# Routed expert stage of a fused graph-attention and mixture-of-experts layer: output product two units behind, two more banks, biases from the table on chip

## The chip, the cores and the metric

The kernel runs on one core of one Trainium2 chip. The metric is the device time of one execution in microseconds; lower is better. The core's engines work side by side and are tied together by semaphores: TensorE (PE; its weight loads are listed as PEld), VectorE (DVE), ScalarE (ACT), GpSimd (POOL) and SyncE (SP), which here only issues DMAs. In the profile a small q behind an engine's name means its sequencer, the part that waits, branches, computes addresses and issues DMAs.

## What is computed

The input x is 128 groups of 128 tokens with 128 features. First comes attention with a mask (adj) over each group's 128 tokens, with 8 heads, then a feed-forward layer with one shared expert and, for each token, 2 of 8 private experts. The part that the change touches, cut down:

```python
shared = gelu(x @ W1s + b1s) @ W2s + b2s
rw = jax.nn.softmax(x @ Wr, axis=-1)
topw, topi = jax.lax.top_k(rw, K)              # K = 2 of E = 8
...
h = gelu(jnp.einsum('bsd,edf->bsef', x, W1p) + b1p)     # D = 128 -> F = 512
priv = jnp.einsum('bsef,efd->bsed', h, W2p) + b2p       # F = 512 -> D = 128
routed = jnp.einsum('bsed,bse->bsd', priv, mask)
x = x + shared + routed
```

## The kernel before, in words

The kernel runs in phases: attention, routing, the shared expert (`shared_phase`, L1049), the routed experts (`routed_phase`, L1279) and a last phase that adds each token's two routed results with their weights and writes the output. Before the routed phase each token's normalised row was written to a table in DRAM (`slots_dram`), once for each of its two experts, in a region for each expert. The routed phase works through NU = 80 units. Units 0 to 55 are whole ones (WHOLE = 56) of 512 rows, units 56 to 79 are half ones of 256 rows; each unit belongs to one expert, whose number stands in a small table (`unit_expert`) that is filled at run time, so every engine that needs the expert reads it from there (`value_load`) and forms addresses with a register.

Each product is made of three float16 products, of a high and a low half of each operand, which add up in PSUM. A unit u goes through these steps:

1. SyncE (`load`, L1330) waits until the result of unit u-6 was read (LEAD = 6), reads the unit's first row, and issues a transposing DMA of the rows into one of eight buffers (L1334), a DMA of their pair numbers (L1335), and, after a second reading of a table, a DMA of the expert's biases (L1339).
2. TensorE (`Ffn.hidden`, L992) computes the first product in four chunks of 128 hidden features, 12 matmuls of 512 columns, into the four banks Z. Chunk c waits until the gelu of chunk c of the unit before was done.
3. ScalarE (`Ffn.activate`, L1015) waits for the biases, then takes gelu of each chunk from Z into `hid` (L1030), which has one buffer for each chunk, and for chunks 0 and 1 also writes the high half (L1021) into `h16`, which has two buffers for units. The first high half of a unit waits until the output product of two units before has ended.
4. VectorE (`Ffn.lows`, L1036) writes the high half of chunks 2 and 3 (L1043) and the low half of all four (L1045).
5. TensorE (`Ffn.output`, L1002) computes the output product, 48 matmuls of 128 columns (L1010), into one of two banks Y, when all four low halves are there and the result of two units before was read from that bank.
6. VectorE (`keep_y`, L1390) adds the expert's second bias and writes the result into one of two buffers (L1395), when the sends out of that buffer have landed.
7. GpSimd (`send`, L1345) takes an own small instruction as a turn (L988) and issues four indirect DMAs (two for a half unit) that scatter the rows into `pairs_dram` (L1350).

The order on each engine is written out by hand, and no engine overtakes: TensorE does hidden(u), then output(u-1); VectorE lows(u), then keep_y(u-1); ScalarE activate(u). `octets` (L1308) writes the first eight units out, loops over the other whole units eight at a time, writes the first eight half units out, and loops over the rest. `hidden`, `output`, `activate` and `lows` serve the shared phase too, whose units are all whole and whose order is the same (L1154 on). The banks B6 and B7 are used only by the routing phase before it.

The lines that set the order on TensorE:

```python
def unit(u, n, w, w1):
    pe.wait_ge(turned[n], turns(u, n, NIN) + 16)
    f.hidden(pe, u, expert(u), n, w)
    if not early(u, 1):
        f.output(pe, u - 1, expert(u - 1), 1 - n % 2, w1)
```

## Time and profile before

| | us |
|---|---|
| median of 3 runs | 1531.09 |
| lowest, highest | 1530.17, 1539.72 |
| profiled execution | 1531.45 |
| its span, first to last instruction | 1529.6 |
| TensorE busy in the span (78%) | 1191.2 |
| VectorE (70%) | 1066.5 |
| GpSimd (62%) | 941.3 |
| ScalarE (54%) | 822.4 |

The profile is of one execution. "Busy" leaves out what the sequencers do. The number behind an arrow is idle time of the engine before an instruction, put down to what ended it; "issue" means that nothing which the profile shows ended it, "remote" that the releaser wasn't found. Ends of matmuls are modelled. The mean granted clock of TensorE is 0.934 of its full 2.4 GHz, the lower level being 1.2 GHz.

### The profile page before, as it was taken

To read this page: it belongs to the slowest core of one execution; us is meant where nothing else is said; L and a number is where in the kernel's file an instruction comes from. 1 tells how busy PE (TensorE), PEld (TensorE's weight loads), DVE (VectorE), ACT (ScalarE), POOL (GpSimd) and SP (SyncE) were. 2 spreads that over 40 slices of the span, in tenths; PEclk is the share of its full clock that TensorE was granted. 3 is DMA by queue.
4 is the path that set the end of the run, shared out by engine and by line. 5 is a ranking of instruction groups with operands and counts; after the bars stand their busy time and mean duration, and the time that the engine had idled before them with its cause. 6 is when DMAs were issued, how large, how long until landed. Compare 5 with 4: busy or idle time off the path is not lost. (4 is left out here: it accounts for less than half of the span.)

```text
span 1529.6 us, 39763 instructions
## 1 busy us (share of the span) xinstructions
PE 1191.2 (78%) x12484; PEld 809.9 (53%) x12485; DVE 1066.5 (70%) x2519; ACT 822.4 (54%) x1416; POOL 941.3 (62%) x1009
## 2 busy tenths in 40 slices
PE   2999999999999999618889978778787887787500
PEld 1566666666666666415565645455455554555400
DVE  2788888888888888646677756555555555555498
ACT  1676666666666666406566745444444455455300
POOL 4357888888888887576566626565555556655400
PEclk9999999999999999959999999999999899999955
DMA  2113333333333322133454324343333333223199
GB/s 74 36 36 83 85 85 84 83 84 83 83 86 83 83 80 60 51 115 94 123 144 126 104 56 85 71 71 67 67 64 66 67 69 78 57 49 53 32 345 312
DMA packets 268092, 136.59 MB, mean 89 GB/s; under 512 B 170310, under 2 KB 246252, under 8 KB 268026
## 3 DMA queue, kind: packets, MB, share of 16 engines
q1 hardware_dynamic: 234490, 93.55, 25.3%
q0 software_dynamic: 16896, 33.86, 7.2%
q10 hardware_dynamic: 16640, 8.39, 1.8%
q8 instruction: 31, 0.51, 0.2%
q14 instruction: 35, 0.29, 0.1%
HBM read 47.95 MB, written 54.04 MB: 67 GB/s over the span
## 5 line engine op out<-in xcount | busy, mean ns | idle before, releaser
L1045 DVE SCALAR_TENSOR_TENSOR h<-hid,h 128x512 f16<-128x512 f32 (+1 forms) x448 | 285.6, 642 | 165.8 <-ACT h L1021 132.1
L1010 PE MATMUL Y<-w,h 128*128 (+1 forms) x4800 | 322.5, 222 | 89.5 <-issue 69.3
L1010 PEld LDWEIGHTS Y<-w,h 128*128 128x128 f16 x4800 | 287.4, 99 | 143.5 <-issue 116.6
L1350 POOL DMA_INDIRECT pairs_dram<-x_rows x272 | 283.0, 1041 | 99.0 <-issue 99.0
L1030 ACT ACTIVATE hid<-Z,x_rows 128x512 f32<-128x512 f32 (+1 forms) x320 | 186.6, 612 | 240.2 <-PE Z L998 196.2
L998 PE MATMUL Z<-x_rows,w 128*128 128x512 f16 (+1 forms) x960 | 217.4, 371 | 33.5 <-issue 21.2
L479 DVE TENSOR_REDUCE smax<-S 128x8 f32<-128x1024 f32 x128 | 155.5, 1215 | 34.1 <-PE S L724 27.0
L1021 ACT ACTIVATE h<-hid 128x512 f16<-128x512 f32 (+1 forms) x256 | 151.0, 590 | 50.2 <-PE Z L998 16.1
L1144 POOL DMA_INDIRECT slots_dram<-x_rows,pair_slot x128 | 127.3, 995 | 78.6 <-PE Z L998 48.7
L482 DVE TENSOR_TENSOR probs<-S,smax 128x1024 f32<-128x1024 f32 x128 | 156.8, 1225 | 14.4
L998 PEld LDWEIGHTS Z<-x_rows,w 128*128 x960 | 88.2, 103 | 138.0 <-issue 83.0
L621 ACT ACTIVATE probs<-probs 128x1024 f32<-128x1024 f32 x128 | 135.3, 1057 | 32.2 <-DVE probs L482 31.9
L366 POOL DMA_INDIRECT slots_dram<-x_rows,pair_slot x116 | 120.9, 1042 | 28.1 <-issue 27.9
L1395 DVE SCALAR_TENSOR_TENSOR x_rows<-Y,logits 128x512 f32<-128x512 f32 (+1 forms) x80 | 48.9, 612 | 116.0 <-remote 67.8
L721 PE MATMUL S<-KT,QT 32*128 32x256 f32 x1024 | 93.2, 433 | 31.6 <-DVE probs L482 29.4
L1030 ACT ACTIVATE hid<-Z,biases 128x512 f32<-128x512 f32 x128 | 86.1, 674 | 56.0 <-PE Z L998 49.1
L998 PE MATMUL Z<-xTu,w 128*128 128x512 f16 x384 | 96.1, 391 | 21.1 <-PEq L1494 10.5
L988 POOL TENSOR_TENSOR turn_pool<-turn_pool 128x1 f32<-128x1 f32 x80 | 19.3, 241 | 148.4 <-DVE x_rows L1395 147.3
L613 ACT ACTIVATE pT<-PT 128x512 f32<-128x512 f32 x127 | 75.7, 596 | 42.7 <-PE PT L735 36.5
L617 ACT ACTIVATE pT<-PT 128x512 f32<-128x512 f32 x127 | 75.4, 594 | 38.0 <-PE PT L748 37.6
L748 PE MATMUL PT<-ident,probs 128*128 128x128 f32 x508 | 79.1, 279 | 8.9 <-ACT pT L613 5.8
L1043 DVE TENSOR_SCALAR h<-hid 128x512 f16<-128x512 f32 (+1 forms) x192 | 80.1, 417 | 4.8 <-issue 4.4
(195 smaller groups left out, 1915.6 us busy)
## 6 DMA issues: line engine op xcount, KB each, us to landing
y_pairs<-pairs_dram SPq DMA_DIRECT2D x32, 512.0 KB, 5.9
x_res<-in_x_dram SPq DMA_DIRECT2D x32, 256.0 KB, 3.5
adj<-in_adj_dram SPq DMA_DIRECT2D x32, 256.0 KB, 3.2
xT_dram<-xT SPq DMA_DIRECT2D x32, 256.0 KB
xTu<-xT_dram SPq DMA_DIRECT2D x32, 256.0 KB
out_dram<-x_res ACTq DMA_DIRECT2D x16, 512.0 KB, 8.1
x_rows<-x SPq DMA_DIRECT2D x30, 256.0 KB
pairs_dram<-x_rows POOLq DMA_INDIRECT x272
```

The costliest lines, as they stand in the source:

```text
L366: pool.indirect_dma_start(slots_dram, bass.IndirectOffsetOnAxis(ap=rt.pair_slot[:, g * GT + j, 0:1], axis=0), row_words[:, g * GT + j, :], ...
L479: dve.tensor_reduce(smax[:].rearrange("p (r e) -> p r e", e=2), S_heads, AX_X, ALU.max).then_inc(s["max_done"], 1)
L482: dve.tensor_tensor(probs[:, b].rearrange("p (r e) k -> p r e k", e=2), S_heads, smax[:].rearrange("p (r e) -> p r e", e=2).unsqueeze(3).t ...
L621: act.activation(pr, pr, ACT.Exp).then_inc(s["exp_done"], 1)
L721: pe.matmul(S_heads[:, r], QT[rows, q, j * P:(j + 1) * P], KT[rows, q, :, j * P:(j + 1) * P], start=True, stop=False)
L998: mm = pe.matmul(self.Z[:, c, 0:w], self.w1[:, k, :, c * P:(c + 1) * P][:, e, :], self.xT[:, b, m, 0:w], start=n == 0, stop=n == 2)
L1010: mm = pe.matmul(self.Y[:, b, j], self.h16[:, b, k, c, j * P:(j + 1) * P], self.w2[:, m, :, c][:, e, :], start=c == 0 and n == 0, stop=c = ...
L1021: act.activation(self.h16[:, b, 0, c, 0:w], self.hid[:, c, 0:w], ACT.Copy, scale=HS).then_inc(self.hi_done, 1)
L1030: act.activation(self.hid[:, c, 0:w], self.Z[:, c, 0:w], ACT.Gelu, bias=bias[:, c:c + 1], scale=1.0 / (XS * WS)).then_inc(self.gelu_done, 1)
L1045: dve.scalar_tensor_tensor(out=self.h16[:, b, 1, c, 0:w], in0=self.hid[:, c, 0:w], scalar=HS, in1=self.h16[:, b, 0, c, 0:w], op0=ALU.mult, ...
L1144: pool.indirect_dma_start(slots_dram, bass.IndirectOffsetOnAxis(ap=rt.pair_slot[:, t, k:k + 1], axis=0), row_words[:, t, :], None).then_in ...
L1350: pool.indirect_dma_start(pairs_dram, bass.IndirectOffsetOnAxis(ap=pair_of[n][:, j:j + 1], axis=0), y_sb[n % NY][:, j], None, bounds_check ...
```

## The change

A constant LATE = 2 is the number of units by which the output product follows. TensorE now does hidden(u), then output(u-2); VectorE lows(u), then keep_y(u-2); both do the last two units after the loop. The split gelu (`h16`) has four buffers in the routed phase, the two new ones in `x_rows`, where the biases' buffers were; the first high half of a unit waits for the output product of four units before. The first product of an odd unit puts chunks 2 and 3 into B6 and B7, and the wait of chunks 2 and 3 is for the gelu of two units before; this is in `hidden` and `activate`, so that the shared phase has it too. SyncE no longer loads biases. ScalarE reads the expert's number itself and takes the biases out of the table `f.biases` with a register.

```diff
--- before.py
+++ after.py
@@ -39,6 +39,7 @@
 BLANK = E * REGION
 SENT = NG - 3
 KEPT = NG
+LATE = 2
 SCALE_COLS = (NT + 1) * E
 
 
@@ -969,6 +970,7 @@
 
         self.turn_pool = sb("turn_pool", [P, 2])
         self.h16 = sb("h16", [P, 2, 2, FC, F], F16)
+        self.pieces = [self.h16[:, b] for b in range(2)]
         self.xT = sb("xTu", [P, 2, 2, UT], F16)
         self.ident = sb("ident_f", [P, P])
 
@@ -989,13 +991,24 @@
                            ALU.add).then_inc(self.took_wait, 1)
 
 
+    def piece(self, b):
+
+        return self.pieces[b % len(self.pieces)]
+
+    def bank(self, b, c):
+
+        if b % 2 and c >= FC - 2:
+            return (self.B6, self.B7)[c - (FC - 2)]
+        return self.Z[:, c]
+
     def hidden(self, pe, u, e, b, w=UT):
 
         for c in range(FC):
-            if not (isinstance(u, int) and u == 0):
-                pe.wait_ge(self.gelu_done, u * FC + (c + 1 - FC))
+            back = 2 if c >= FC - 2 else 1
+            if not (isinstance(u, int) and u < back):
+                pe.wait_ge(self.gelu_done, u * FC + (c + 1 - back * FC))
             for n, (k, m) in enumerate(((0, 0), (0, 1), (1, 0))):
-                mm = pe.matmul(self.Z[:, c, 0:w], self.w1[:, k, :, c * P:(c + 1) * P][:, e, :], self.xT[:, b, m, 0:w],
+                mm = pe.matmul(self.bank(b, c)[:, 0:w], self.w1[:, k, :, c * P:(c + 1) * P][:, e, :], self.xT[:, b, m, 0:w],
                                start=n == 0, stop=n == 2)
             mm.then_inc(self.z_ps, 1)
 
@@ -1007,7 +1020,7 @@
         for j in range(w // P):
             for c in range(FC):
                 for n, (k, m) in enumerate(((0, 0), (0, 1), (1, 0))):
-                    mm = pe.matmul(self.Y[:, b, j], self.h16[:, b, k, c, j * P:(j + 1) * P], self.w2[:, m, :, c][:, e, :],
+                    mm = pe.matmul(self.Y[:, b % 2, j], self.piece(b)[:, k, c, j * P:(j + 1) * P], self.w2[:, m, :, c][:, e, :],
                                    start=c == 0 and n == 0, stop=c == FC - 1 and n == 2)
         mm.then_inc(self.y_ps, 1)
 
@@ -1016,9 +1029,9 @@
 
         def hi(c):
             act.wait_ge(self.gelu_done, u * FC + c + 1)
-            if c == 0 and not (isinstance(u, int) and u < 2):
-                act.wait_ge(self.y_ps, u - 1)
-            act.activation(self.h16[:, b, 0, c, 0:w], self.hid[:, c, 0:w], ACT.Copy, scale=HS).then_inc(self.hi_done, 1)
+            if c == 0 and not (isinstance(u, int) and u < len(self.pieces)):
+                act.wait_ge(self.y_ps, u + 1 - len(self.pieces))
+            act.activation(self.piece(b)[:, 0, c, 0:w], self.hid[:, c, 0:w], ACT.Copy, scale=HS).then_inc(self.hi_done, 1)
 
         for c in range(FC):
 
@@ -1027,7 +1040,7 @@
                 act.wait_ge(self.lo_done, u * FC + (c + 1 - FC))
             if 0 < c <= self.scaled_by_act:
                 hi(c - 1)
-            act.activation(self.hid[:, c, 0:w], self.Z[:, c, 0:w], ACT.Gelu, bias=bias[:, c:c + 1],
+            act.activation(self.hid[:, c, 0:w], self.bank(b, c)[:, 0:w], ACT.Gelu, bias=bias[:, c:c + 1],
                            scale=1.0 / (XS * WS)).then_inc(self.gelu_done, 1)
         if self.scaled_by_act == FC:
             hi(FC - 1)
@@ -1040,10 +1053,10 @@
                 dve.wait_ge(self.hi_done, u * self.scaled_by_act + c + 1)
             else:
                 dve.wait_ge(self.gelu_done, u * FC + c + 1)
-                dve.tensor_scalar(self.h16[:, b, 0, c, 0:w], self.hid[:, c, 0:w], HS, None, ALU.mult).then_inc(self.scaled, 1)
+                dve.tensor_scalar(self.piece(b)[:, 0, c, 0:w], self.hid[:, c, 0:w], HS, None, ALU.mult).then_inc(self.scaled, 1)
                 dve.wait_ge(self.scaled, u * (FC - self.scaled_by_act) + c - self.scaled_by_act + 1)
-            dve.scalar_tensor_tensor(out=self.h16[:, b, 1, c, 0:w], in0=self.hid[:, c, 0:w], scalar=HS,
-                                     in1=self.h16[:, b, 0, c, 0:w], op0=ALU.mult, op1=ALU.subtract).then_inc(self.lo_done, 1)
+            dve.scalar_tensor_tensor(out=self.piece(b)[:, 1, c, 0:w], in0=self.hid[:, c, 0:w], scalar=HS,
+                                     in1=self.piece(b)[:, 0, c, 0:w], op0=ALU.mult, op1=ALU.subtract).then_inc(self.lo_done, 1)
 
 
 def shared_phase(nc, ctx, d, f, rt, x_res, pair_weight, x_rows, row_words, row_sent, xT_dram, slots_dram):
@@ -1295,10 +1308,10 @@
     at += NY * 2 * UT
     pair_of = [spare[:, at + n * 2 * GT:at + (n + 1) * 2 * GT].bitcast(U32) for n in range(NIN)]
     at += NIN * 2 * GT
-    bias_of = [spare[:, at + n * 2 * FC:at + (n + 1) * 2 * FC].bitcast(F32) for n in range(NIN)]
+    f.pieces = f.pieces + [spare[:, at + n * 2 * FC * UT:at + (n + 1) * 2 * FC * UT].rearrange("p (k c t) -> p k c t", k=2, c=FC)
+                           for n in range(2)]
     f.scaled_by_act = FC - 2
     slot_halves = slots_dram.bitcast(F16)
-    bias_in = [sem(f"bias_in{n}") for n in range(NIN)]
     turned = [sem(f"rows_turned{n}") for n in range(NIN)]
     numbers_in = [sem(f"numbers_in{n}") for n in range(NIN)]
     sent = [sem(f"y_sent{n}") for n in range(NY)]
@@ -1313,7 +1326,7 @@
             for n in range(NIN):
                 unit(NIN * r + n, n, UT, UT)
         for n in range(NIN):
-            unit(WHOLE + n, n, HALF, HALF if n >= 1 else UT)
+            unit(WHOLE + n, n, HALF, HALF if n >= LATE else UT)
         with eng.Fori(WHOLE // NIN + 1, NU // NIN) as r:
             for n in range(NIN):
                 unit(NIN * r + n, n, HALF, HALF)
@@ -1335,8 +1348,6 @@
             sp.dma_start(pair_of[n][:, 0:w // P].unsqueeze(2), slots_dram[bass.ds(row, w), P:P + 1].rearrange("(j p) o -> p j o", p=P),
                          allow_slow_non_contiguous=True)\
                 .then_inc(numbers_in[n], 16)
-            e = sp.value_load(unit_expert[0:1, bass.ds(u, 1)], min_val=0, max_val=E - 1)
-            sp.dma_start(bias_of[n].unsqueeze(1), f.biases[:, bass.ds(e, 1)]).then_inc(bias_in[n], 16)
 
         octets(sp, load)
 
@@ -1365,17 +1376,18 @@
         def unit(u, n, w, w1):
             pe.wait_ge(turned[n], turns(u, n, NIN) + 16)
             f.hidden(pe, u, expert(u), n, w)
-            if not early(u, 1):
-                f.output(pe, u - 1, expert(u - 1), 1 - n % 2, w1)
+            if not early(u, LATE):
+                f.output(pe, u - LATE, expert(u - LATE), (n - LATE) % NIN, w1)
 
         octets(pe, unit)
-        f.output(pe, U - 1, expert(U - 1), 1, HALF)
+        for u in range(U - LATE, U):
+            f.output(pe, u, expert(u), u % NIN, HALF)
 
     @block.scalar
     def _(act):
         def unit(u, n, w, w1):
-            act.wait_ge(bias_in[n], turns(u, n, NIN) + 16)
-            f.activate(act, u, bias_of[n], n % 2, w)
+            e = act.value_load(unit_expert[0:1, bass.ds(u, 1)], min_val=0, max_val=E - 1)
+            f.activate(act, u, f.biases[:, e], n, w)
 
         octets(act, unit)
 
@@ -1397,12 +1409,13 @@
                                      op0=ALU.mult, op1=ALU.add).then_inc(f.y_read, 1)
 
         def unit(u, n, w, w1):
-            f.lows(dve, u, n % 2, w)
-            if not early(u, 1):
-                keep_y(u - 1, (n - 1) % NIN, w1)
+            f.lows(dve, u, n, w)
+            if not early(u, LATE):
+                keep_y(u - LATE, (n - LATE) % NIN, w1)
 
         octets(dve, unit)
-        keep_y(U - 1, NIN - 1, HALF)
+        for u in range(U - LATE, U):
+            keep_y(u, u % NIN, HALF)
 
 
 def combine_phase(nc, ctx, x_res, pair_weight, pairs_dram, out):
```

## Rows read from the trace of the kernel before

**Rows 1.** The timeline, head and end: start, us, engine, line, operation, tiles.

```profile
901.97 1.34 SPq L1334 DMA_TRANSPOSE x_rows<-slots_dram  x1
...
906.02 1.26 SPq L1334 DMA_TRANSPOSE x_rows<-slots_dram  x1
906.24 7.21 PE L998 MATMUL Z<-x_rows,w 128*128 128x512 f16 x24 [5.95 <-DMA x_rows<-slots_dram]
...
1338.83 2.77 PE L998 MATMUL Z<-x_rows,w 128*128 128x256 f16 x12
```

**Rows 2.** Windows: stretch, its length, each engine's busy time (instructions), PEclk, DMA, GB/s.

```profile
906.00:1326.00 420.00, 344.01 (x3305) 221.95 (x3306) 231.81 (x384) 202.66 (x332) 234.42 (x266) 0.94 0.34 69
```

**Rows 3.** Groups by line, 906 to 1339: count, busy us, mean ns, idle before, releasers.

```profile
L1010 PE MATMUL Y<-w,h 128*128 x2688 | 183.6, 223 | 59.6 <-issue 52.6 <-DVE h L1045 6.7
L998 PE MATMUL Z<-x_rows,w 128*128 128x512 f16 x672 | 177.4, 410 | 26.4 <-issue 17.8 <-DMA x_rows<-slots_dram 6.0 <-ACT hid L1030 1.9
...
L1030 ACT ACTIVATE hid<-Z,x_rows 128x512 f32<-128x512 f32 x224 | 145.2, 676 | 201.8 <-PE Z L998 168.1 <-remote 23.8 <-issue 9.8
```

**Rows 4.** The timeline of TensorE, two units that ran free.

```profile
1231.67 2.84 PE L1010 MATMUL Y<-w,h 128*128 x48
...
1236.95 2.84 PE L1010 MATMUL Y<-w,h 128*128 x48
```

**Rows 5.** The timeline, a blocked output product (unit 28), with the first and last such.

```profile
953.86 2.32 PE L1010 MATMUL Y<-w,h 128*128 x29 [1.23 <-DVE h L1045]
...
1124.29 0.69 DVE L1045 SCALAR_TENSOR_TENSOR h<-hid,h 128x512 f16<-128x512 f32 x1
1125.12 2.38 PE L1010 MATMUL Y<-w,h 128*128 x34 [0.77 <-issue]
...
1133.54 1.89 PE L998 MATMUL Z<-x_rows,w 128*128 128x512 f16 x4
...
1330.56 3.91 PE L1010 MATMUL Y<-w,h 128*128 x42 [1.20 <-issue]
```

**Rows 6.** The timeline, a load and units 26 to 28.

```profile
1072.35 1.26 SPq L1334 DMA_TRANSPOSE x_rows<-slots_dram  x1
...
1103.52 2.76 PE L998 MATMUL Z<-x_rows,w 128*128 128x512 f16 x12
...
1115.97 2.76 PE L998 MATMUL Z<-x_rows,w 128*128 128x512 f16 x12
...
1119.44 0.69 ACT L1030 ACTIVATE hid<-Z,x_rows 128x512 f32<-128x512 f32 x1 [3.98 <-PE Z L998]
```

**Rows 7.** The timeline of ScalarE in the shared stage.

```profile
853.84 0.69 ACT L1030 ACTIVATE hid<-Z,biases 128x512 f32<-128x512 f32 x1 [1.54 <-PE Z L998]
...
860.05 0.69 ACT L1030 ACTIVATE hid<-Z,biases 128x512 f32<-128x512 f32 x1 [1.62 <-PE Z L998]
```

**Rows 8.** The timeline of GpSimd, the sends of unit 27.

```profile
1126.38 0.76 POOL L988 TENSOR_TENSOR turn_pool<-turn_pool 128x1 f32<-128x1 f32 x1
...
1131.16 0.97 POOL L1350 DMA_INDIRECT pairs_dram<-x_rows  x1 [0.30 <-issue]
```

**Rows 9.** Single lines: count, duration in ns as min/median/max, first and last start.

```profile
L1339 SPq DMA_DIRECT2D x_rows<-biases x80: 2/544/842, 904.7 to 1425.5; - x80
...
L1391 DVEq FUSED_REGOPS  x88: 57/190/206, 917.5 to 1440.5; - x88
L1391 DVEq TENSOR_LOAD <-unit_expert x80: 300/307/548, 916.9 to 1440.1; - x80
```

**Rows 10.** The timeline of TensorE in the half units.

```profile
1412.15 1.85 PE L1010 MATMUL Y<-w,h 128*128 x24 [0.55 <-issue]
...
1416.18 1.82 PE L1010 MATMUL Y<-w,h 128*128 x24 [0.55 <-issue]
```

**Rows 11.** DMA queues in 1030 to 1330: packets, MB, share of 16 engines.

```profile
q1 hardware_dynamic: 64848, 9.87, 21.6%
q0 software_dynamic: 4923, 10.10, 9.9%
```

## Prediction

> **What bounds the kernel now.** I read the windows first, to see which engine is full in the stage that is changed, then the groups of instructions, then the timeline, since a mean over a stage hides what a single unit waits for.
>
> The routed stage runs from the first weight product of unit 0 at 906.24 to the first one of unit 57 at 1338.83 [rows 1]: 432.6 us for 56 whole units, 7.72 us each (the first product of unit 56 lies within, the output product of unit 56 not). No engine is full in it: in 906 to 1326 TensorE is busy 344 of 420 us, VectorE 232, ScalarE 203, GpSimd 234, and the mean granted clock is 0.94 [rows 2]. The groups say what TensorE's idle time is: before the output products (L1010) 59.6 us, before the first products (L998) 26.4, and 52.6 and 17.8 of these are put down to "issue", no release that the profile shows [rows 3]. So the busy TensorE is the bound in the mean, and the question is what its stops are.
>
> The timeline gives three kinds of unit. Free: Y of one unit starts at 1231.67, Y of the next at 1236.95, that is 5.28 us for 12 first products and 48 output products, with nothing between [rows 4]. Blocked: VectorE's last low half of unit 28 ends at 1124.29+0.69 = 1124.98, and Y of that unit starts 0.14 us later, at 1125.12: it had waited for it. Its first 34 matmuls run at full pace (2.38 us), then one to three come every 0.7 us, and only at 1133.54 is the next Z reached: 8.4 us for a Y that takes 2.7, and the clock is low afterwards [rows 5]. There are seven blocks of this kind, 8 us and more, at units 6, 15, 21, 28, 32, 37 and 55; the first and the last start at 953.86 and 1330.56. Each of the seven starts 0.14 to 0.23 us after the low half it needs, as do 16 of the 56 whole units in all, and of the products that didn't wait none takes over 5 us. Late: Z of unit 28 starts at 1115.97 and its first chunk is through some 0.8 us later, but its gelu starts at 1119.44 [rows 6]; ScalarE had been idle for 3.98 us. The end of a matmul thus reaches the other engines up to 3 to 5 us late in some units. The shared stage, same products with the same order, shows the chain that results: gelu of chunk 0 at 853.84 and at 860.05, 6.21 us apart, each right after the wait for the low halves [rows 7]. So the chain is: late signal, late gelu, late low half, TensorE stands at the wait ahead of Y, and afterwards it starves.
>
> **The change part by part.**
>
> Output product two units behind. Y(u) moves from behind Z(u+1) to behind Z(u+2). From the start of Z(u) to the last low half is 6.5 us if the signal is prompt and 9.0 if it is late (1115.97 to 1124.98 [rows 5, 6]). Y(u) now wants it at 5.28+2.60 = 7.9 us, after the change at 13.2. The wait is gone in both cases, and with it, by my reading, the seven long blocks. What is late next: Y(u-2) also waits for VectorE to have read Y(u-4)'s half of the bank, and VectorE reads Y after the lows of the unit, now with a product that is one unit older, so this is no later than before. Behind a waiting keep_y on VectorE stand the lows of the next unit, and for these wait ScalarE's gelu and TensorE's Z. keep_y waits for the sends.
>
> The sends give the next floor. With work waiting, GpSimd takes from 1126.38 to 1131.16+0.97 = 1132.13 for a unit's four sends, 5.75 us [rows 8]; that fits into the 7.72 of now with 2 us to spare.
>
> Four split-gelu buffers. ScalarE's first scaling waits for Y(u-4) in place of Y(u-2); with Y two behind that is the same slack or more. Cost nothing: same instructions, same sizes.
>
> Two more banks. Chunks 2 and 3 of odd units go elsewhere, so Z of chunk 2, 3 waits for the gelu of two units before. TensorE stood for gelu (ACT hid) 1.9 us in all [rows 3]: worth 0 to 2 us. It applies to the shared stage too, whose chain [rows 7] doesn't run over banks; there between a gain of 32 x 0.4 us (an "issue" stop inside Z) and a loss of nothing; I take 0.
>
> Biases from the table on chip. SyncE loses a DMA, 0.54 us of issue, and a reading of the table, which on VectorE takes 0.31 and 0.19 of register work [rows 9]: with some space 1.3 us of a load. In the stage it is worth nothing: the load of unit 26 went out at 1072.35 and its Z began at 1103.52 [rows 6]. At the head it counts: loads come 4.05 us apart there (901.97, 906.02) and Z(1) waits for its own [rows 1]. With loads 1.3 us closer, that of Z(2) is 2.6 us earlier and Z(2) no longer stands behind Y(0), which still waits for its low half. Between 0 and 4 us; I take 2.4. ScalarE gains a reading, which no row shows on it: by VectorE's again some 0.5 us a unit, 40 us in 80 units if it were bare, 0 if it runs while the gelu before it does. ScalarE was idle 201.8 us before the gelus [rows 3], which covers it: I take 0. Its cover is gone only if ScalarE's chain sets the pace.
>
> Loads. load(u) waits for keep_y(u-6), which comes a unit later, so the lead of a load over its Z shrinks. It was 1103.52 - 1072.35 = 31 us at unit 26 [rows 6]; a unit of 7.7 less, and five units at 6.3 in place of 7.7, leave 16 us, against 4.3 us from issue to Z at the head (901.97 to 906.24 [rows 1]). Nothing.
>
> Half units. There Y starts at 1412.15 and 1416.18, 4.03 us apart, with 0.55 us before each that ends with "issue" [rows 10]: TensorE's own reading of the table and register work, twice a unit. The change leaves them. From 1338.83, Z of unit 57, to the end of Z(73) before 1412.15 the pace is 4.45 us ((1410.1 - 1338.8) / 16), so that these could give up to 16 x 0.45 = 7; I take 0, since no row says that their stops go.
>
> **The sum.** What is the pace without blocked products? Not 5.28: units 26 and 27 had none, and Z starts at 1103.52 and 1115.97 [rows 6], two units apart, 6.2 us each. Some short starving and low clock stay besides: I take 6.3. Bounds: 5.75, GpSimd's own pace, and 6.9, if every "issue" stop stays (70.4 us over 56 = 1.26 [rows 3]) on top of 5.28/0.94 = 5.62 at the stage's clock [rows 2]. So 56 x (7.72 - 6.3) = 79.5, head 2.4: 82 us. The profiled execution took 1531.45 us with a span of 1529.6, 0.4 above the median of the runs; 1531.45 - 82 = 1449.5, and against the median 1449.
>
> **Rivals.**
>
> GpSimd's floor. The starving goes altogether and the sends set the pace: 56 x (7.72 - 5.75) = 110 and 2.4: 1419. For it: TensorE can do 5.28. Against it: stretches without a blocked product run at 6.2.
>
> The starving stays. It isn't the wait that starts it, but TensorE's supply of instructions, in any Y that runs long: pace 6.9, 46 + 2.4 us: 1483. For it: products that didn't wait also stop at times, up to 5 us long. Against it: the seven of seven. The Trainium skill (Runtime: NRT & Kernel Launch, Instruction fetch mechanics) says that a taken branch to code outside the two pages at hand forces a fetch by DMA, and that fetches are otherwise hidden. In the looped units from 1030 to 1330 the DMA view lists only the queues q1 and q0, and no instruction queue [rows 11], so these stops are no such fetch. By that rule the stops would come once in eight units and stay under this change, which is this rival's 1483.
>
> Something else keeps 7.7: the late signals themselves set the pace through gelu and VectorE, whatever TensorE's order: 1525 to 1531. For it: 168 us of ScalarE's idle time end with Z [rows 3]. Against it: the shared stage has the late signals in every unit and runs at 6.21 [rows 7].
>
> Slower: the blocked wait moves from Y's head to Z's. If TensorE's signals are held until it next stands still, and it stands no more at Y, gelu(u,0) comes after Y, and Z(u+1) waits for it. A unit then has 5.28 us of products, some 1.0 for the late gelu, and in a share f of the units a starving block of 8.4 - 2.7 = 5.7 us after the stop. It decides from 6.3 + 5.7 f over 7.7, one unit in four; it was one in eight. At 7 of 16, as the waits now have it, the pace is 8.8: 1531 + 60 = 1590. For it: signals come late in about half the units. Against: they come also in the midst of Y [rows 6], with no wait.
>
> **How the numbers follow.** My forecast 0.55; starving stays 0.20; GpSimd's floor 0.13; no change 0.06; slower 0.06. The likeliest time is 1449 us. The range 1415 to 1500 takes in the floor (1419) and the starving (1483) with a margin, and leaves the last two cases and some edges out. About 1% is what a measurement of this kernel tells from no change: faster by over 1% 0.88, within 1% 0.06, slower by over 1% 0.06.
>
> **What would show it.** Right: no wait of TensorE for the low half (L1045) outside head and tail; no Y of a whole unit of 8 us; Z of whole units some 6.3 us apart; half units still at 4.0; granted clock over 0.95 in the stage; gelus still late after Z in some units, without harm. Wrong: long Y blocks that start with no wait (then the starving has another cause); "issue" idle before L1010 unchanged at 50 us or more; TensorE waiting before Z for gelu in many units; GpSimd's sends with no idle time between units (then its floor decides and the time is near 1419).

## The result, and the profile after

The changed kernel takes 1551.4 us (median of 23 runs, 1536.0 to 1557.4) against 1533.4 for the kernel before (23 runs on the same chip): ratio 1.0134, 95% interval 1.0105 to 1.0164, slower by 1.3%. The forecast was 1449 us, in a range of 1415 to 1500. The profiled execution took 1531.99 us with a span of 1530.2; it is quicker than each of the 23 timed ones, so the profile shows where the expected gain went, and not the 1.3%. The ratios leave out slow runs, of which the slowest, one of six of the second kernel with 28 products, took 2005 us at a granted clock of 0.66.

The timeline of the changed kernel, TensorE, first and last mark of the whole units and the output product of unit 2 (start, us, engine, line, operation, tiles):

```profile
910.62 0.60 PE L1011 MATMUL Z<-x_rows,w 128*128 128x512 f16 x1 [6.03 <-issue]
...
931.73 1.98 PE L1023 MATMUL Y<-w,x_rows 128*128 x27
934.24 0.27 PE L1023 MATMUL Y<-w,x_rows 128*128 x2 [0.53 <-issue]
935.68 0.27 PE L1023 MATMUL Y<-w,x_rows 128*128 x2 [1.17 <-issue]
937.14 0.37 PE L1023 MATMUL Y<-w,x_rows 128*128 x2 [1.19 <-issue]
...
939.96 1.55 PE L1023 MATMUL Y<-w,x_rows 128*128 x13 [1.13 <-issue]
941.31 2.60 PE L1011 MATMUL Z<-x_rows,w 128*128 128x512 f16 x6
...
1332.58 0.38 PE L1011 MATMUL Z<-x_rows,w 128*128 128x256 f16 x2
```

The same, VectorE: the last low half of unit 2, which this product needs.

```profile
925.69 0.69 DVE L1058 SCALAR_TENSOR_TENSOR x_rows<-hid,x_rows 128x512 f16<-128x512 f32 x1
```

The same, GpSimd, the last of a row of sends with nothing between them but 0.3 us each:

```profile
933.83 0.99 POOL L1361 DMA_INDIRECT pairs_dram<-x_rows  x1 [0.16 <-issue]
935.12 0.97 POOL L1361 DMA_INDIRECT pairs_dram<-x_rows  x1 [0.30 <-issue]
936.40 0.97 POOL L1361 DMA_INDIRECT pairs_dram<-x_rows  x1 [0.30 <-issue]
937.68 0.97 POOL L1361 DMA_INDIRECT pairs_dram<-x_rows  x1 [0.30 <-issue]
```

Windows, and groups of 906 to 1339, of the changed kernel:

```profile
906.00:1326.00 420.00, 340.80 (x3259) 220.55 (x3260) 235.11 (x389) 205.71 (x336) 231.16 (x265) 0.93 0.33 70
```

```profile
L1011 PE MATMUL Z<-x_rows,w 128*128 128x512 f16 (+1 forms) x524 | 140.2, 412 | 26.2 <-issue 25.3 <-ACT hid L1043 0.4
L1043 ACT ACTIVATE hid<-Z,biases 128x512 f32<-128x512 f32 (+1 forms) x174 | 113.8, 671 | 206.3 <-PE Z L1011 140.7 <-remote 45.7 <-PE B L1011 16.9
L1023 PE MATMUL Y<-w,x_rows 128*128 x1344 | 92.1, 221 | 32.6 <-issue 32.2
L1023 PE MATMUL Y<-w,h 128*128 x1344 | 89.7, 222 | 21.3 <-issue 20.9
```

What to see. The change does what it says: the low half of unit 2 is ready at 926.38, its product starts 5.35 us later, after other work, with no wait before it; no output product of a whole unit waits for its low half any more. And yet this one runs 27 matmuls, then one or two at a time, and takes 9.6 us up to the next first product: it starves like the blocked ones of before [rows 5], with nothing to be blocked by. (Starving means here that TensorE stands between single matmuls and the profile shows nothing that it waits for; a send is one indirect DMA of GpSimd.) The starving ends 1.3 us after GpSimd's row of sends ends (937.68 + 0.97 = 938.65). Whole units go from 1338.83 - 906.24 = 432.6 us [rows 1] to 1332.58 - 910.62 = 422.0: 10.6 us where 79.5 were expected. Even these are not all gain: with the output product two units behind, one whole output product (2.7 us at the least) that lay within this stretch before now lies behind its end. Between the first products of units 8 and 56, where both kernels do the same work, the gain is 1.8 us in 48 units. TensorE's idle time with "issue" before the output products is 32.2 + 20.9 = 53.1 us, where it was 52.6 [rows 3]; before the first products it is 25.3 + 3.0 = 28.3 us, where it was 17.8. So the waits that the change took away came back as starving. Busy time and clock in the window are the same within about 1% [rows 2]. The form changed: in place of seven long blocks among the 56 output products there are now one of 9.8 us, six of 5 to 6 and 49 of 2.8 to 5. The rest of the 10.6 us is offset outside: the first routed product comes 4.4 us later, from the first product of unit 57 to that of unit 79 it takes 98.9 us in place of 95.2 (1.3 us of it for a whole output product in place of a half one), and from there to the end 98.7 in place of 95.6.

### The profile page after: what moved, and what is told of

It reads as the page before. It is cut to its first block and busy times, and to the rows that moved or that the text cites. A ratio compares the mean times of both kernels' runs of the same rounds, so it can differ in the third digit from the quotient of the medians.

```text
span 1530.2 us, 40037 instructions
## 1 busy us (share of the span) xinstructions
PE 1197.1 (78%) x12484; PEld 813.3 (53%) x12485; DVE 1067.9 (70%) x2519; ACT 823.5 (54%) x1417; POOL 943.7 (62%) x1009
## 5 line engine op out<-in xcount | busy, mean ns | idle before, releaser
L1043 ACT ACTIVATE hid<-Z,biases 128x512 f32<-128x512 f32 (+1 forms) x336 | 208.0, 632 | 300.7 <-PE Z L1011 201.4
L1058 DVE SCALAR_TENSOR_TENSOR h<-hid,h 128x512 f16<-128x512 f32 (+1 forms) x288 | 186.8, 655 | 108.9 <-ACT h L1034 87.2
L1023 PE MATMUL Y<-w,h 128*128 (+1 forms) x3168 | 207.5, 221 | 42.4 <-issue 35.5
L1023 PEld LDWEIGHTS Y<-w,h 128*128 128x128 f16 x3168 | 188.0, 99 | 72.1 <-issue 56.0
L1011 PE MATMUL Z<-x_rows,w 128*128 128x512 f16 (+1 forms) x720 | 168.0, 376 | 31.4 <-issue 28.8
L1023 PE MATMUL Y<-w,x_rows 128*128 x1632 | 114.3, 221 | 39.8 <-issue 36.4
L1058 DVE SCALAR_TENSOR_TENSOR x_rows<-hid,x_rows 128x512 f16<-128x512 f32 (+1 forms) x160 | 98.2, 617 | 64.7 <-ACT x_rows L1034 60.4
L1023 PEld LDWEIGHTS Y<-w,x_rows 128*128 128x128 f16 x1632 | 98.9, 98 | 60.0 <-issue 52.6
L1011 PEld LDWEIGHTS Z<-x_rows,w 128*128 x720 | 65.1, 103 | 110.8 <-issue 70.5
L1034 ACT ACTIVATE h<-hid 128x512 f16<-128x512 f32 (+1 forms) x176 | 105.9, 602 | 25.9 <-PE Z L1011 7.7
```

The costliest lines, as they stand in the source:

```text
L1011: mm = pe.matmul(self.bank(b, c)[:, 0:w], self.w1[:, k, :, c * P:(c + 1) * P][:, e, :], self.xT[:, b, m, 0:w], start=n == 0, stop=n == 2)
L1023: mm = pe.matmul(self.Y[:, b % 2, j], self.piece(b)[:, k, c, j * P:(j + 1) * P], self.w2[:, m, :, c][:, e, :], start=c == 0 and n == 0, st ...
L1034: act.activation(self.piece(b)[:, 0, c, 0:w], self.hid[:, c, 0:w], ACT.Copy, scale=HS).then_inc(self.hi_done, 1)
L1043: act.activation(self.hid[:, c, 0:w], self.bank(b, c)[:, 0:w], ACT.Gelu, bias=bias[:, c:c + 1], scale=1.0 / (XS * WS)).then_inc(self.gelu_ ...
L1058: dve.scalar_tensor_tensor(out=self.piece(b)[:, 1, c, 0:w], in0=self.hid[:, c, 0:w], scalar=HS, in1=self.piece(b)[:, 0, c, 0:w], op0=ALU.m ...
```

## The experiments

Paces are from the timelines: (start of the first product of unit 56 - that of unit 8) / 48. By this the kernel before has 7.58 us a whole unit and the changed one 7.55. The jobs ran on several chips; the kernel before, timed beside each, took 1532 to 1563 us, so a ratio is always to its own job, and a pace, which comes from one profiled execution, carries the chip in it: the changed kernel itself had 7.55 in one job and 8.23 in another. The kernels that leave something out ran twice each, the one with four empty sends eight times.

**Parts of the change alone** (one chip; before 1563.3).

```
p1: bank() returns self.Z[:, c]; biases by SyncE's DMA; LATE = 2, four buffers
p2: LATE = 1, two buffers, biases by SyncE's DMA; bank() as changed
p3: LATE = 1, two buffers, bank() returns self.Z[:, c]; biases by ScalarE's value_load
p4: the changed kernel, but bank() returns self.Z[:, c] and back = 1
```

> The output product two units behind and four split-gelu buffers, without the two more banks and with the biases loaded by DMA as in the kernel before. T1 (the forecast's: the wait of the output product on its low half starts the starving) would give a ratio of 0.95; the trace of the changed kernel already speaks against it. T2 (TensorE's supply of instructions limits a routed unit, whatever TensorE waits for): 1.00, 0.99 to 1.005, with whole units some 7.5 us apart. T4 (the loss sits in the banks or in ScalarE's table reading, and the lag gains): 0.99 or below, with the first routed product at 906.2, as before.

> The kernel before with the two more banks for chunks 2 and 3 of odd units alone. T4 by its banks: slower, 1.005 or more, with the first routed product 4 us later than 906.2, as in the trace of the changed kernel, and the routed stage as before. T2: 1.00 within 0.3%, and the 4 us are the difference between two executions.

> The kernel before with the biases read by ScalarE from the table on chip alone. T4 by ScalarE's reading: slower, 1.008 to 1.02 (some 0.2 to 0.4 us in each of 80 units, since gelu stands in the chain), with half units longer than 4.0 us. T2: 1.00 within 0.3%, since SyncE's load loses more instructions than ScalarE gains.

> The changed kernel without the two more banks. If the banks are what costs (T4): 1.00 or below against the kernel before; if ScalarE's reading is: as the changed kernel, 1.013; if neither but the lag itself: 1.013 too, and then the run of the lag alone has it as well.

Measured: lag and four buffers 1.000 (0.997 to 1.003), pace 8.17 us on this chip; banks 0.998 (0.996 to 1.001); ScalarE's reading 1.003 (1.000 to 1.007), half units not longer than in the others; the change without banks 1.000 (0.997 to 1.003). The first routed product starts between 911.6 and 915.8 in all four, with and without banks. So none of the parts does anything but ScalarE's reading, perhaps 5 us, and its interval reaches down to 1.000. T4, that a part of the change costs what the lag gains, falls.

**What starves TensorE.** These kernels leave out or change work: with plain stores the output rows are in the wrong order; without loads the units after the eighth compute on old rows; with constant experts they use wrong weights.

```
-            for j in range(w // P):
-                pool.indirect_dma_start(pairs_dram, ..., y_sb[n % NY][:, j], None, ...)
+    # SyncE, in load(u), behind its wait for y_read, for unit u - LEAD
+            sp.dma_start(pairs_dram[bass.ds(at, w), :].rearrange("(j p) c -> p j c", p=P),
+                         y_sb[n % NY][:, 0:w // P]).then_inc(sent[n % NY], 16)
```

> The changed kernel with GpSimd's scattered sends replaced: SyncE stores each unit's output by one plain DMA to consecutive rows (rows in the wrong order; GpSimd issues nothing in the routed stage). T3 (the transfers starve TensorE, the sends among them): whole units at 7.0 us or less in place of 7.5 to 8.2. T2 (TensorE's own supply of instructions, by its register work and its count of instructions): whole units stay within 0.2 us of the changed kernel's on the same chip.

> As the run with plain stores, and from unit 8 on no transposed loads and no loads of pair numbers either (units compute on the rows of units 0 to 7). T3 by the loads: whole units at 6.0 us or less. T2: still 7.0 us or more.

> As the run without loads, and TensorE reads no expert from the table: its weights' addresses are constants (expert n for the unit's place n in its octet). T2 by the register work: whole units at 5.6 us or less, where the run without loads stays at 7; half units at 3.0 in place of 4.4. T3: as the run without loads in the whole units.

> The changed kernel with constant experts on TensorE, and nothing else taken away. T2 by the register work: whole units at 6.3 us or less. T3: whole units stay within 0.3 us of the changed kernel's; half units may be quicker in both (3.0 to 3.8 in place of 4.4), since they are bound by TensorE's register work.

Measured (before 1542.6 there): plain stores 1386.6 us, ratio 0.905 (0.879 to 0.931), pace 5.33; without loads too 1387.5, 5.32; with constant experts too 1359.0, 5.27, and half units 2.84 us in place of 4.03; constant experts alone 0.989 (0.960 to 1.017), 7.37, and half units 4.17 in place of the changed kernel's 4.41. Timeline of TensorE and one gelu, and window, with plain stores:

```profile
1099.79 1.46 PE L1011 MATMUL Z<-x_rows,w 128*128 128x512 f16 x6
1101.08 1.46 PE L1011 MATMUL B<-x_rows,w 128*128 128x512 f16 x6
1102.38 2.84 PE L1023 MATMUL Y<-w,x_rows 128*128 x48
1105.06 1.24 PE L1011 MATMUL Z<-x_rows,w 128*128 128x512 f16 x5
...
1106.08 0.69 ACT L1043 ACTIVATE hid<-Z,biases 128x512 f32<-128x512 f32 x1 [1.40 <-PE Z L1011]
```

```profile
960.00:1200.00 240.00, 238.48 (x2708) 173.71 (x2706) 186.44 (x316) 165.97 (x272) 0.00 (x0) 1.00 0.45 99
```

The sends are the whole of it: without them a unit lasts 5.27 us, save 0.45 us more at one in eight; TensorE is busy 238 of 240 us at clock 1.00; and the late signals are gone too, since gelu starts 1.0 us after the start of its product (1106.08 - 1105.06) in every whole unit from the ninth on. The DMA engines are busier than in the changed kernel meanwhile (share 0.45 against 0.35 in the same window), so traffic as such isn't the cause, and taking away the loads changes nothing. With the sends gone, TensorE's reading of the table and its register work cost the half units 1.2 us each, and the whole units only the 0.45 us at one in eight: with constant experts TensorE is busy all of 960 to 1200, though the loops' branches are still there. With the sends in place constant experts save the half units 0.25 us, not 1.2; the expectation of 3.0 to 3.8 us missed.

**What in a send does it** (before 1531.9).

```
s2: plain stores, and in GpSimd's block:
+                pool.indirect_dma_start(pairs_dram, bass.IndirectOffsetOnAxis(ap=none[:], axis=0),
+                    f.b2s[:], None, bounds_check=TOP * NT * P - 1, oob_is_err=False)   # none: row 32768 in all
s3: pool.dma_start(pairs_dram[bass.ds(at, w), :]..., y_sb[n % NY][:, 0:w // P])  # one a unit
s1: the kernel before with plain stores
```

> The changed kernel with the plain stores, and GpSimd's four indirect DMAs for each unit put back with all their row numbers out of bounds, so that they move no data. If GpSimd's making of the descriptors is what starves TensorE: whole units back at 7.0 to 8.2 us. If it is the writing of 512 scattered rows: 5.3 to 5.6 us, as with plain stores alone.

> The changed kernel with one plain DMA a unit to consecutive rows, issued by GpSimd in place of its four scattered ones. If any DMA that GpSimd issues starves TensorE: 6 us or more. If it is the indirect ones, whose descriptors are made one by one: 5.3 us.

> The kernel before (output product one unit behind, two buffers, no more banks, biases by DMA) with the plain stores by SyncE in place of GpSimd's scattered sends. If the sends are the cause of nearly all of the 7.6 us, whole units drop here too: to 6.2 if the chain through the low halves then decides, as in the shared stage, and then the change is worth 0.9 us a unit (5.3 against 6.2) once the sends are gone; to 5.3 if prompt signals leave the low halves in time, and then the change is worth nothing with or without the sends.

Measured: with four indirect DMAs that move nothing 1545.0 us, ratio 1.007 (1.002 to 1.012), pace 7.94: the whole effect is back. GpSimd's group (906 to 1339), and its queue (1030 to 1330: packets, MB, share):

```profile
L1377 POOL DMA_INDIRECT pairs_dram<-b2s_rows,x_rows x210 | 214.9, 1023 | 77.0 <-issue 77.0
```

```profile
q0 software_dynamic: 4768, 0.09, 1.2%
```

0.09 MB where the changed kernel's sends move 10.45 in this stretch, and the same 1023 ns each. The packets are nearly as many as the changed kernel's (4768 against 5093), only almost empty. So neither the scattered writing nor its bytes starve TensorE, but something that goes with GpSimd's work of that 1 us or with its empty packets; the runs don't part these two any further. The Trainium skill (Perfetto Trace Analysis, DMA Instruction — SWDGE (GPSIMD)) says that the end shown for such an instruction is the moment when the last descriptor is generated, not when data has moved; the 1023 ns with and without data agree with that. One plain DMA a unit by GpSimd: 0.916 (0.909 to 0.923), pace 5.56, a little above the 5.3 expected if only the indirect ones starve TensorE and far from the 6 of the other case. The kernel before with plain stores: 1399.4, 0.913 (0.906 to 0.920), pace 5.34, so that with the sends gone the lag is worth nothing in whole units: with prompt signals the low half is ready in time one unit behind too. What the change may be worth there lies in the half units: 4.02 us against 4.41, one execution of each, on two chips. In the first eight units it is 4.88 against 5.32, but 0.33 of this 0.44 only says that one more output product lies behind the end of the stretch.

**How much of it does it.** Two of the empty indirect DMAs a unit, three, and four in every second unit:

> As the run with four indirect DMAs a unit that move no data, but with two of them for a whole unit. If each costs TensorE its own share: whole units at some 6.6 us, halfway between the 5.33 of plain stores and the 7.94 of four. If the loss comes only when GpSimd issues without a pause: 5.3 to 5.7 us.

> Three indirect DMAs a whole unit that move no data (one for a half unit). With 5.33, 5.44 and 7.94 us for none, two and four: if there is a threshold of GpSimd's share, 5.5 to 5.8 us or 7 us and more, according to the side on which three lies; if the loss grows evenly from two on, 6.7 us.

> As the run with two indirect DMAs a unit that move no data, but with four of them in every second unit and none between: the same number, in bursts twice as long. If only the mean share of time in which GpSimd makes descriptors counts: whole units at 5.4 to 5.5 us, as with two in each. If a burst of four, some 5 us, is itself enough: the units with a burst go to 7 us or more and the mean to 6.2 to 6.6.

Measured paces: none 5.33, two 5.44, three 6.87, four 7.94; four in every second unit 6.36 (ratios 0.897, 0.957 and 0.933 for the three kernels). Three came nearest to even growth from two on (6.7), not to a threshold. The five kernels ran on four chips, two and three on slower ones (1563 and 1557 us for the kernel before), four on a quicker one (1532), so the steps from two to three and from three to four are known to some tenths of a us only. Four in every second unit are the same number as two in each, and cost ten times as much: the length of a burst counts. TensorE and GpSimd of that last kernel:

```profile
1013.25 2.94 PE L1023 MATMUL Y<-w,x_rows 128*128 x39
1016.74 0.22 PE L1023 MATMUL Y<-w,x_rows 128*128 x1 [0.55 <-issue]
1017.47 0.61 PE L1023 MATMUL Y<-w,x_rows 128*128 x8 [0.52 <-issue]
...
1021.10 2.84 PE L1023 MATMUL Y<-w,x_rows 128*128 x48
1023.78 2.75 PE L1011 MATMUL Z<-x_rows,w 128*128 128x512 f16 x12
```

```profile
1011.62 0.99 POOL L1377 DMA_INDIRECT pairs_dram<-b2s_rows,x_rows  x1 [0.53 <-issue]
1012.91 0.97 POOL L1377 DMA_INDIRECT pairs_dram<-b2s_rows,x_rows  x1 [0.30 <-issue]
1014.19 0.97 POOL L1377 DMA_INDIRECT pairs_dram<-b2s_rows,x_rows  x1 [0.31 <-issue]
1015.47 0.97 POOL L1377 DMA_INDIRECT pairs_dram<-b2s_rows,x_rows  x1 [0.30 <-issue]
1019.09 0.19 POOL L990 TENSOR_TENSOR turn_pool<-turn_pool 128x1 f32<-128x1 f32 x1 [2.65 <-DVE x_rows L1420]
1026.28 0.20 POOL L990 TENSOR_TENSOR turn_pool<-turn_pool 128x1 f32<-128x1 f32 x1 [7.00 <-DVE x_rows L1420]
```

The burst begins at 1011.62; TensorE runs on at full pace until some 1016, then stops and trickles until about 1 us past the burst's end at 1016.44; the next unit, from 1018.50 to 1023.78, is whole. Two in a row (2.3 us) are nearly covered (0.1 us), the third costs 1.4 us and the fourth 1.1. It looks as if TensorE lived on a store of something whose supply the burst slows; that this is its instructions stays an inference, since no row shows it. It is no fetch of instructions by DMA: from 1020 to 1330, while the loop turns, the DMA view lists no instruction queue in the kernel before, in the changed one or in the one with four empty sends, and does list one from 980 to 1020.

**A stage where four in a row cost little.** The shared stage of the kernel before has the same 60 products a unit, and GpSimd issues four indirect DMAs a unit there too, into `slots_dram`. Windows, one unit of TensorE, and its sends:

```profile
804.00:866.00 62.00, 56.63 (x601) 37.23 (x600) 48.48 (x80) 43.07 (x70) 39.00 (x40) 1.00 0.44 123
```

```profile
795.92 2.75 PE L998 MATMUL Z<-xTu,w 128*128 128x512 f16 x12
798.51 2.84 PE L1010 MATMUL Y<-w,h 128*128 128x128 f16 x48
801.20 3.06 PE L998 MATMUL Z<-xTu,w 128*128 128x512 f16 x12
```

```profile
798.20 0.96 POOL L1144 DMA_INDIRECT slots_dram<-x_rows,pair_slot  x1 [0.86 <-PE Z L998]
799.47 1.02 POOL L1144 DMA_INDIRECT slots_dram<-x_rows,pair_slot  x1 [0.30 <-issue]
800.79 0.96 POOL L1144 DMA_INDIRECT slots_dram<-x_rows,pair_slot  x1 [0.30 <-issue]
802.06 0.96 POOL L1144 DMA_INDIRECT slots_dram<-x_rows,pair_slot  x1 [0.31 <-DMA slots_dram<-x_rows,pair_slot]
```

Forty sends lie in 62 us, in bursts of four, one to a unit of 6.2 us. The signals are late as in the routed stage (gelu 3.0 to 3.7 us after the start of its product in every unit from 801 to 869), but TensorE's idle time with "issue" is 2.8 us in ten units, where in the routed stage it is over 1 us in each, and the unit shown runs at the full 5.28 us. So a burst of four is not enough by itself to starve TensorE; something of the routed stage has to come with it. The stages differ in that the shared one loops over two units and the routed one over eight, in the table readings and computed addresses of every engine, and in where the sends write. The addresses on TensorE alone are not it (constant experts alone: 7.37); the rest no run here parts.

**Does TensorE starve, or does it stop?** A kernel that leaves the sends and needs fewer instructions: 12 products of 512 columns and 4 transposes for 48 products of 128 columns.

```
+        for c in range(FC):
+            for n, (k, m) in enumerate(((0, 0), (0, 1), (1, 0))):
+                mm = pe.matmul((self.B6, self.B7)[b % 2][:, 0:w], self.w2[:, m, :, c][:, e, :], self.piece(b)[:, k, c, 0:w], ...)
...
+        act.activation(self.yT[:, b % 2, 0:w], (self.B6, self.B7)[b % 2][:, 0:w], ACT.Copy)...
...
+        for j in range(w // P):
+            mm = pe.transpose(self.Y[:, b % 2, j], self.yT[:, b % 2, j * P:(j + 1) * P], self.ident[:])
```

> A kernel with the scattered sends left as they are, that needs fewer instructions of TensorE: the output product with the weights standing and 512 tokens moving (12 products in place of 48), its result taken out by ScalarE and turned back by 4 transposes, three units behind; no more banks. If the sends starve TensorE of instructions, a unit of 28 instead of 60 products loses much less: whole units at 6.0 to 6.8 us and 1450 to 1490 us on a chip where the kernel before takes 1533 (ratio 0.95 to 0.97). If they stop TensorE for a time of their own, whatever it executes: 7.5 us or more, ratio 1.00 or above.

> The output product with 512 tokens moving, as before, with ScalarE taking its result out a unit later and ahead of the unit's gelus, and six banks for the first product (one for the turned product and one for its rows are enough then). If TensorE's waits for gelu (27 us from 960 to 1290) are what is left besides the starving: whole units at 5.9 to 6.3 us, 0.95 to 0.965 of the kernel before. If the gelus are late for the sends' sake and not for want of banks: 6.7, as the first version, and 0.98.

Measured: 1501.7 us against 1531.9, ratio 0.982 (0.976 to 0.988), pace 6.79; unstarved units take 5.62. The pace is at the edge of the 6.0 to 6.8 expected, and the ratio misses its 0.95 to 0.97. The second version, with ScalarE taking the result out one unit later and ahead of the gelus and six banks for the first product: 1516.8 against 1563.2 on another chip, ratio 0.964 (0.960 to 0.969), pace 7.24 in its profiled execution. Groups of the second version in 960 to 1290:

```profile
L1016 PE MATMUL Z<-x_rows,w 128*128 128x512 f16 x414 | 103.2, 393 | 25.9 <-issue 23.7 <-ACT hid L1073 1.8
...
L1040 PE MATMUL B<-h,w 128*128 128x512 f16 x276 | 71.0, 412 | 12.1 <-ACT x_rows L1048 12.1
```

In the first version the group of the first products was this:

```profile
L1012 PE MATMUL Z<-x_rows,w 128*128 128x512 f16 (+1 forms) x588 | 137.6, 374 | 32.0 <-ACT hid L1069 27.3 <-issue 4.7
```

The waits for gelu fell from 27.3 us to 1.8; "issue" rose from 4.7 to 23.7, so it seems that most of that wait had covered a starving. TensorE now also waits 17.5 us (12.1 in the row shown) for ScalarE to take out the turned product, 5.8 in the first version. The pace is not the 5.9 to 6.3 expected, and the two versions ran on two chips. Both beat both kernels. What the sends cost a unit, over the unstarved pace, is 1.2 and 1.6 us with 28 products (6.79 and 7.24 less 5.62), where with 60 it is 2.7 on the first chip (7.94 less 5.27, empty sends) and 3.0 on the second (the changed kernel's 8.23 less 5.27). Needing fewer instructions roughly halves the loss, which speaks for a supply of instructions and against a stop of a length of its own; but 28 products still stop.

**The changed kernel once more**, with and without its banks (before 1563.2):

> The changed kernel once more, so that it stands on one chip with its version without the two more banks. If the 1.3% belong to the change: 1.010 to 1.017 here too. If they belong to the chip or the hour: 1.00 within 0.5%, as its parts gave.

> The changed kernel without the two more banks, once more. If the banks together with the lag cost the 1.3%: 1.00, and 1% below the changed kernel on this chip. If not: the same ratio as the changed kernel.

Measured: 1565.2 us, ratio 1.002 (0.999 to 1.004), and without banks 1565.0, ratio 1.001 (0.999 to 1.003). The 1.3% don't come back on this chip, and the banks have no part in them.

## Why the prediction was wrong, step by step

**The step that failed** is "the wait is gone in both cases, and with it, by my reading, the seven long blocks", and the 79.5 us from it. The wait went, the starving didn't: 10.6 us, and 1.8 of them in the 48 units where both kernels do the same work. Each of the seven blocks did begin right after a low half, but that has a cause in common with the starving: behind the last low half VectorE reads the output product of the unit before, and this sets off GpSimd's four sends, behind those still waiting. In the trace of before each of the seven has five sends that run during it, and no other whole unit's product more than four: the window of unit 28 [rows 5] ran from 1125.12 to 1133.54, and sends lay back to back until 1132.13 [rows 8]. I had rows 5 and 8 side by side, and used the sends only as a floor of GpSimd's own pace. Seven of seven was a coincidence of triggers, not a cause. GpSimd in that window, of before:

```profile
1124.01 1.09 POOL L1350 DMA_INDIRECT pairs_dram<-x_rows  x1 [0.30 <-issue]
1125.40 0.97 POOL L1350 DMA_INDIRECT pairs_dram<-x_rows  x1 [0.30 <-issue]
1126.38 0.76 POOL L988 TENSOR_TENSOR turn_pool<-turn_pool 128x1 f32<-128x1 f32 x1
1127.30 1.01 POOL L1350 DMA_INDIRECT pairs_dram<-x_rows  x1 [0.16 <-issue]
1128.61 0.97 POOL L1350 DMA_INDIRECT pairs_dram<-x_rows  x1 [0.30 <-issue]
1129.89 0.97 POOL L1350 DMA_INDIRECT pairs_dram<-x_rows  x1 [0.30 <-issue]
```

The size was too high besides, by the forecast's own reading: the pace of 6.3 without blocks was taken from two units. The other 48 units from the first product of unit 2 to that of unit 57 that hold none of the seven blocks take 6.97 us each, so that without the blocks, and with all else as it was, 56 units would have gained 42 us and not 79.5.

**The late signals** were taken as given and as the start of the chain. They go with the bursts and don't start the starving: with plain stores gelu follows the start of its product by 1.0 us, in the shared stage with its four sends a unit by 3.0 to 3.7; but in the run with the lag alone (pace 8.17) and in the one with four empty sends (7.94) TensorE starves in full though in units 8 to 55 gelu is never more than 2.0 us behind. Why some kernels with bursts have late signals and others don't is open.

**The rivals.** "The starving stays" named the supply of instructions, and the mechanism is nearest to what the runs show; its price of 6.9 assumed that the waits' share would still be gained (measured 7.55), and it laid the starving to any long product, where it needs a burst of more than two sends. The Trainium skill's rule beside it (Runtime: NRT & Kernel Launch, Instruction fetch mechanics), that a taken branch out of the pages at hand forces a fetch, doesn't tell these stops: with plain stores, under the same branches, 0.45 us is lost at a unit in eight, and nothing else; with constant experts besides, not even that. "GpSimd's floor" at 5.75 can't be reached while GpSimd slows TensorE on the way there. "No change" (1525 to 1531) had the time of the profiled execution, for the wrong reason, and lies below the median of 1551; "slower" (1590, TensorE waiting for gelu before Z) didn't happen: 0.4 us of such waits.

**Terms at nothing.** Banks: right (1.000 and 1.001 without them, 1.002 with). Four buffers, loads: right; the pace without loads is the same. ScalarE's reading, taken as 0 of 0 to 40: 0.3%, some 5 us, uncertain. Head, taken as 2.4: Z of unit 8 follows that of unit 0 by 54.1 us in place of 56.1, but with one output product fewer before it, at least 2.7 us, so no gain shows. The forecast counted an output product that only moves to a later place. Half units at 0: 3.7 us worse in the profiled execution, 1.3 of it by the same count. The 4.4 us ahead of the stage: in the profiles of the other kernels the first routed product starts at 906 to 917, with and without banks, so this is one execution against another.

**Open.** Why the change measured 1.3% slower on the first chip and 0.2% on another is not settled; none of its parts, nor the lag and the reading together, showed such a loss. By what way GpSimd's indirect DMAs slow the others is not shown either, nor why the routed stage suffers so much more from them than the shared one; a routed loop over two units would be the nearest test. A kernel that parts its four sends into two bursts with a pause between was not tried.

## What to carry to other kernels

When an engine trickles ("issue" between single instructions) look at what the other engines do in the same microseconds, and test by taking away the suspect rather than the wait: a coincidence, even seven of seven, can have a common trigger. A scattered DMA by GpSimd can cost more than its own time and its bytes: in the routed stage here the third and fourth in a row took about a microsecond each from a TensorE that runs many short instructions, in the shared stage hardly anything. Where TensorE starves beside such bursts, try plain DMAs if the order allows, at most two indirect ones in a row, and fewer and wider products. And an improvement of slack is worth nothing where slack wasn't what stopped the engine: run the kernel without its suspected bottleneck first, here 5.33 us a unit for the changed order and 5.34 for the old.

## What the hardware showed that I had not expected

- GpSimd's indirect DMA with every row out of bounds takes the same 1023 ns, and slows TensorE as one that moves 64 KB (pace 7.94 against 7.55 to 8.23).
- TensorE is slowed on a delay: two of these DMAs a unit cost 0.1 us, three 1.5, four 2.6 in the routed stage. In the shared stage four a unit leave 0.3 us of idle time with "issue" a unit.
- The granted clock of the stage is 0.94 with the starving and 1.00 without (0.90 to 0.91 on the chips where the kernel takes 1563 us), so that stops cost twice: after unit 28's block in the kernel before, the 12 first products took 5.30 us in place of 2.76, at a granted clock of 0.50.
- TensorE's completions reached ScalarE 3 us and more after the start of the product only beside bursts of four sends, and not beside all of them: with plain stores they came after 1.0 in all looped whole units, with four empty sends after 2.0 at most.
